# An adaLN transformer block on one core: the row of maxima is sent ahead of the third batch's stacking, and the first batch's second norm moves into the prologue

**Profile.** One profiled execution on the slowest core, in us unless ns is written; L12 is line 12 of the kernel. 1 busy time (PEld: TensorE's weight loads), 2 busy tenths in 40 slices (PEclk: granted clock), 3 DMA queues, 4 the chain that ended last, 5 costly groups with the idle time before them and its releaser, 6 DMA issues. The chain is left out here.

```text
span 1283.9 us, 26860 instructions
## 1 busy us (share of the span) xinstructions
PE 1218.9 (95%) x9908; PEld 807.8 (63%) x9908; DVE 998.2 (78%) x1802; ACT 678.4 (53%) x1249; POOL 628.8 (49%) x705
## 2 busy tenths in 40 slices
PE   6749999999999999889999999999999999998997
PEld 5327777777777776665666666566656656665655
DVE  6858888888888886455557778977987897789888
ACT  5557777777777766443444444434534353453342
POOL 4425555565566555444445343335335333536785
PEclk9979999999999999999999999999999999999999
DMA  7422222222222320010001000100010003000122
GB/s 212 150 64 73 77 74 78 76 76 71 73 71 72 113 73 25 9 50 1 1 1 50 1 2 1 51 1 1 1 50 1 1 2 115 1 1 25 58 91 91
DMA packets 81987, 63.68 MB, mean 50 GB/s; under 512 B 7328, under 2 KB 76864, under 8 KB 81728
## 3 DMA queue, kind: packets, MB, share of 16 engines
q1 hardware_dynamic: 81856, 61.95, 16.5%
HBM read 44.99 MB, written 16.81 MB: 48 GB/s over the span
## 5 line engine op out<-in xcount | busy, mean ns | idle before, releaser
L1756 PE MATMUL bank<-h2h,gu_h 128*128 128x256 f16 (+1 forms) x640 | 190.4, 298 | 3.3 <-DVE hT L1591 3.0
L789 POOL TENSOR_TENSOR kst<-q,qst 128x512 f16<-128x512 f32 x80 | 93.2, 1165 | 198.5 <-ACT qst L1160 198.5
L1756 PE MATMUL bank<-h2h,gu_l 128*128 128x256 f16 (+1 forms) x640 | 189.3, 296 | 0.0
L1756 PE MATMUL bank<-h2l,gu_h 128*128 128x256 f16 (+1 forms) x640 | 189.2, 296 | 0.0
L2238 PE MATMUL bank<-dn_h,qst 128*128 128x256 f16 x640 | 174.5, 273 | 1.7 <-DVE acc L1565 1.6
L2238 PE MATMUL bank<-dn_h,kst 128*128 128x256 f16 x640 | 174.4, 273 | 0.0
L2238 PE MATMUL bank<-dn_l,qst 128*128 128x256 f16 x640 | 174.4, 273 | 0.0
L1391 DVE TENSOR_REDUCE mx<-bank 128x8 f32<-128x2048 f32 x64 | 146.3, 2286 | 14.9 <-PE bank L1828 14.6
L1197 ACT ACTIVATE prob<-bank 128x512 f32<-128x512 f32 x80 | 47.9, 598 | 197.6 <-PE bank L2181 197.6
L789 POOL TENSOR_TENSOR kst<-hT,qst 128x512 f16<-128x512 f32 x80 | 94.3, 1178 | 114.0 <-ACT qst L1160 113.8
L879 ACT ACTIVATE prob<-bank 128x2048 f32<-128x2048 f32 x64 | 120.1, 1877 | 55.0 <-PE bank L1852 55.0
(11 more groups left out here) (246 smaller groups left out, 3259.0 us busy)
## 6 DMA issues: line engine op xcount, KB each, us to landing
qst<-q_scratch SPq DMA_DIRECT2D x96, 64.0 KB, 3.0
kst<-k_scratch SPq DMA_DIRECT2D x96, 64.0 KB, 3.0
xa<-in_x SPq DMA_DIRECT2D x16, 256.0 KB, 2.8
staged<-in_gate_t SPq DMA_DIRECT2D x8, 512.0 KB, 4.1
staged<-in_up_t SPq DMA_DIRECT2D x8, 512.0 KB, 5.2
staged<-in_down_t SPq DMA_DIRECT2D x8, 512.0 KB, 6.1
xr<-in_x SPq DMA_DIRECT2D x16, 256.0 KB, 2.7
residual<-xr SPq DMA_DIRECT2D x16, 256.0 KB, 2.2
```

Source lines behind the costliest of these rows:

```text
L789: pool.tensor_tensor(hidw_l[:, j, tokens], hf[half], hidw_h[:, j, tokens], ALU.subtract).then_inc(s["hidw_lo"], 1)
L1756: mm = pe.matmul(dst, w, a, start=(i == 0), stop=(i == len(terms) - 1))
```

**Timings so far.**

- time, median of 3 runs: 1285.07 us (1284.53 to 1285.08)
- profiled execution: 1285.72 us, span 1283.9 us
- TensorE (PE) busy: 1218.9 us, 95%
- VectorE (DVE) busy: 998.2 us, 78%
- ScalarE (ACT) busy: 678.4 us, 53%
- GpSimd (POOL) busy: 628.8 us, 49%
- PE busy from 64 to 96 us: 15.62 of 32 us, mean granted clock 0.73
- PE busy from 96 to 128 us: 31.86 of 32 us, mean granted clock 1.00

**Task.**

```python
h = layernorm(x) * (1 + ca) + sa
x = x + ga * attention(h)            # 16 batches of 256 tokens, 16 heads of 16
h = layernorm(x) * (1 + cb) + sb     # the second norm
w = top_p(softmax(h @ router_w.T))   # 8 experts, all of them computed
for e in range(8):
    out += (silu(h @ gate_w[e].T) * (h @ up_w[e].T)) @ down_w[e].T * w[:, e:e+1]
x = x + gb * out
```

**Modification.** It reorders work; nothing is added to or taken from the computation. In the DMA queue the second batch's row of maxima goes ahead of the third batch's twelve stacking DMAs. In the prologue VectorE takes the second batch's last maxima ahead of the first batch's projection, and TensorE issues the projection behind that batch's last scores; ScalarE's order follows. The first batch's second norm, its transposes and its split into `h2h` and `h2l` move from iteration 3 into the end of the prologue. Its eight gate/up pieces run in slots 0 to 7 of iteration 3, not in slots 2 to 7 of iteration 3 and slots 0 and 1 of iteration 4, which are left without a piece.

```diff
@@ -284,6 +284,10 @@
 
         def piece_of(c, slot):
 
+            if first_time(c, 3):
+                return (c.at(-3), slot)
+            if first_time(c, 4) and slot < 2:
+                return (c.at(-5), slot)
             return (c.at(-3), slot - 2) if slot >= 2 else (c.at(-4), slot + 6)
 
         def early_bank(c, slot):
@@ -494,8 +498,8 @@
                 load_next(1)
                 write_queries(third)
                 write_keys(third)
+                write_maxima(second)
                 stack(third)
-                write_maxima(second)
                 store_residual(first)
 
             def load_next(e):
@@ -610,6 +614,12 @@
                     pool.tensor_tensor(ties[:, :, :, :], before[:, :, :, :], rp[:, :, :].unsqueeze(2).to_broadcast([P, TT, E, E]),
                                        ALU.mult).then_inc(s["weighed_ready"], 1)
 
+            def feed_forward_low(b):
+
+                wait(pool, s["h2h_ready"], b.n + 1)
+                pool.tensor_tensor(h2l[:, :, bass.ds(S * b.n, S)], h2T[:, :, :], h2h[:, :, bass.ds(S * b.n, S)],
+                                   ALU.subtract).then_inc(s["h2l_ready"], 1)
+
             def queries_low(b):
 
                 wait(pool, s["qh_ready"], b.n + 1)
@@ -648,10 +658,8 @@
                 hidden_low(b1, 7)
                 hidden_low(q, 0)
                 divided(b2, 0)
-                if b3.real:
-                    wait(pool, s["h2h_ready"], b3.n + 1)
-                    pool.tensor_tensor(h2l[:, :, bass.ds(S * b3.n, S)], h2T[:, :, :], h2h[:, :, bass.ds(S * b3.n, S)],
-                                       ALU.subtract).then_inc(s["h2l_ready"], 1)
+                if b3.real and not first_time(b3, 0):
+                    feed_forward_low(b3)
                 if ahead.real:
                     inverse_deviation(mv1, ve1, rs1, nb1, 1, ahead.n)
 
@@ -700,6 +708,7 @@
                 residual(first)
                 inverse_deviation(mv2, ve2, rs2, nb2, 2, 0)
                 input_low(fourth)
+                feed_forward_low(first)
 
             first_batches()
             run_stage_one(iteration)
@@ -930,6 +939,17 @@
                 wait(act, s["sc_done"], GROUPS * b.n - GROUPS)
                 wait(act, s["scr_written"], 64 * b.n - 64)
                 act.activation(kh[:, b.par, :, :], k32[:, :, :], ACT.Copy).then_inc(s["kh_ready"], 1)
+
+            def feed_forward_input(b):
+
+                wait(act, s["t2_done"], b.n + 1)
+                wait(act, s["h2l_ready"], b.n)
+                if b.n == 0:
+                    act.wait_ge(s["modv_ready"], 4)
+                    act.wait_ge(s["gates_ready"], 2)
+                modulated(h2T, misc[1], 1, b.n, "h2T_ready")
+                wait(act, s["h2T_ready"], 2 * (b.n + 1))
+                act.activation(h2h[:, :, bass.ds(S * b.n, S)], h2T[:, :, :], ACT.Copy).then_inc(s["h2h_ready"], 1)
 
             def first_high():
 
@@ -994,22 +1014,24 @@
                 exponentials_of(first, 2)
                 input_high(third)
                 exponentials_of(first, 3)
-                attention_high(first, 0)
                 values(second)
                 normalise(xn1, rs1, nb1, 1, xa[:, 1, :, :], 3)
+                attention_high(first, 0)
                 queries(third)
                 queries_high(third)
                 keys(third)
                 attention_high(first, 1)
                 keys_high(third)
-                values(third)
                 for j in range(IJ):
                     split_piece(1, j)
-                split_dn(1, 1)
+                values(third)
                 exponentials_of(second, 0)
                 input_turned(fourth)
+                normalise(xn2, rs2, nb2, 2, xr[:, 0, :, :], 0)
                 input_high(fourth)
+                feed_forward_input(first)
                 exponentials_of(second, 1)
+                split_dn(1, 1)
 
             def iteration(q):
                 ahead, b1, b2, b3, b4 = q.at(1), q.at(-1), q.at(-2), q.at(-3), q.at(-4)
@@ -1028,20 +1050,11 @@
                 hidden_high(b1, 6)
                 hidden_high(b1, 7)
                 tanh_piece(q, 0)
-                if b3.real:
-                    if first_time(b3, 0):
-                        act.wait_ge(s["gates_ready"], 2)
+                if b3.real and not first_time(b3, 0):
                     normalise(xn2, rs2, nb2, 2, xr[:, b3.par, :, :], b3.n)
                 hidden_high(q, 0)
-                if b3.real:
-
-                    wait(act, s["t2_done"], b3.n + 1)
-                    wait(act, s["h2l_ready"], b3.n)
-                    if first_time(b3, 0):
-                        act.wait_ge(s["modv_ready"], 4)
-                    modulated(h2T, misc[1], 1, b3.n, "h2T_ready")
-                    wait(act, s["h2T_ready"], 2 * (b3.n + 1))
-                    act.activation(h2h[:, :, bass.ds(S * b3.n, S)], h2T[:, :, :], ACT.Copy).then_inc(s["h2h_ready"], 1)
+                if b3.real and not first_time(b3, 0):
+                    feed_forward_input(b3)
                 if q.real:
                     queries(q)
 
@@ -1466,8 +1479,8 @@
                 maxima_of(first, 1)
                 modulation(1)
                 maxima_of(first, 2)
+                maxima_of(first, 3)
                 queries_spread(second)
-                maxima_of(first, 3)
                 maxima_kept(first, 5)
                 maxima_of(second, 0)
                 input_statistics(third)
@@ -1479,18 +1492,18 @@
                         turned(first, 0)
                     split_gu(0, j + 1, j)
                 split_dn(0, 0)
-                turned_back(first, third, 0)
                 split_weights(1, wo_l, wop32, wo_h)
                 split_weights(2, wr_l, wr32, wr_h)
                 output_bias()
+                maxima_of(second, 1)
+                turned_back(first, third, 0)
                 turned(first, 1)
-                maxima_of(second, 1)
+                maxima_of(second, 2)
                 turned_back(first, third, 1)
-                maxima_of(second, 2)
                 queries_spread(third)
+                maxima_of(second, 3)
                 dve.wait_ge(s["bov_ready"], 1)
                 projected(first)
-                maxima_of(second, 3)
                 maxima_kept(second, 5)
                 maxima_of(third, 0)
                 residual_statistics(first)
@@ -1981,25 +1994,26 @@
                 value_bias_out()
                 scores_transposed_of(first, 3)
                 weighted_values(third, 2)
+
+                pe.wait_ge(s["exp_done"], GROUPS)
+                scores_of(second, 1)
                 weighted_values(third, 3)
-
-                scores_of(second, 1)
                 pe.wait_ge(s["hh_ready"], 3)
                 pe.wait_ge(s["hl_ready"], 3)
                 pe.wait_ge(s["v_ready"], 2 * TT)
                 query_or_key(third, 0)
+                scores_of(second, 2)
                 query_or_key(third, 1)
-                scores_of(second, 2)
+                scores_of(second, 3)
                 pe.wait_ge(s["k32_ready"], 6)
                 pe.wait_ge(s["wsplit_l"], 5)
                 projection(first)
-                scores_of(second, 3)
-                pe.wait_ge(s["q32_ready"], 6)
-                value(third)
                 pe.wait_ge(s["max_done"], 2 * GROUPS)
                 pe.wait_ge(s["bov_ready"], 1)
                 maxima_turned(second, 5)
                 scores_of(third, 0)
+                pe.wait_ge(s["q32_ready"], 6)
+                value(third)
                 pe.wait_ge(s["xn1_ready"], 4 * TT)
                 pe.wait_ge(s["proj_ready"], 1)
                 transpose_tiles(7, xn1, "t1_done")
@@ -2007,6 +2021,9 @@
                 scores_transposed_of(second, 0)
                 pe.wait_ge(s["exp_done"], GROUPS + 1)
                 scores_of(third, 1)
+                pe.wait_ge(s["xn2_ready"], TT)
+                pe.wait_ge(s["hT_ready"], 8)
+                transpose_tiles(7, xn2, "t2_done")
                 pe.wait_ge(s["max_done"], 2 * GROUPS + 2)
                 scores_transposed_of(second, 1)
 
@@ -2103,7 +2120,8 @@
                 gate_up_piece(q, 0)
                 weighted_values(q, 0)
                 weighted_values(q, 1)
-                ln2_transposed()
+                if not first_time(q, 3):
+                    ln2_transposed()
                 q_or_k(0)
 
                 scores_transposed(q, 1)
```

**Estimate beforehand.** No engine was the limit at the prologue's end: TensorE waited 9.10 us for a DMA with the second batch's row of maxima. 6.2 + 1.3 - 0.5 + 0.5 = 7.5 us gained gave 1277.6 us, range 1274.8 to 1280.6.

**After the run.** About level: a run takes 0.41% less time than it did.

The kernel takes 1279.74 us after the change (median of 6 runs, 1279.19 to 1280.21) against 1284.89 us before (median of 6, 1282.82 to 1287.95): 0.9959 of the time, 95% interval 0.9948 to 0.9970, so it is faster by about 5.2 us. The profiled execution took 1280.05 us, span 1278.2 us; TensorE's busy time hardly differs (1218.1 us after).

What follows compares the result with a forecast made beforehand.

Steps and rivals of the forecast that it cites:

- the row being ready sooner: End of prologue, VectorE: second batch's last maxima no longer wait for the first batch's projection; estimated 1.3 us gained.
- the largest term: End of prologue, DMA queue: second batch's row of maxima, sent ahead of the third batch's stacking, takes 6.2 us off the path.
- the term of the moved pieces: Iterations 3 and 4: 2.6 us of pieces move, router waits nearly cancel, transposes leaving iteration 3 give some 0.5 us.
- The loss on ScalarE: End of prologue: second batch's second exponentials queue behind the second norm on ScalarE; estimated 0.5 us lost.
- The shift: After the changed iterations: TensorE is nearly full, so the 7.5 us gained lasts to the end.
- strongest contrary case: Prologue, iterations 3 and 4: row gains 6.2 us, norm costs 3.5, pieces take 5.3; 1287.7 us, chance of slower 0.03.

**Why the prediction was right, and which of its steps missed.**

The forecast was 1277.6 us, 7.5 us faster, from four terms: 6.2 us for a row of maxima that no longer waits behind twelve other DMAs, 1.3 us for the row being ready sooner, 0.5 us lost to a longer queue on ScalarE, and about 0.5 us gained in the iterations. The kernel became 5.2 us faster. Two of the four terms missed: the row was ready no sooner, and the iterations lost 1.0 us; the queue gave a little more than forecast. The time, 1279.74 us, lies within the range of 1274.8 to 1280.6 us because the largest term held and the range was 5.8 us wide.

**The main cause is the order of the DMA queue, and it was forecast well.** TensorE stood still for 9.10 us because one queue issued twelve stacking DMAs, 5.57 us of issuing, ahead of the two DMAs of 4 KB with the row that TensorE needed next. With the row first, the time from the row being ready to the transposed scores fell from 9.56 to 2.92 us, that is by 6.6 us. With only this order of the queue changed in the kernel before, the time fell from 1285.03 to 1277.41 us (ratio 0.9946, 0.9933 to 0.9959); with only this undone in the changed kernel it was 1287.89 us, more than before (ratio 1.0018, 1.0008 to 1.0029). So the one line is the whole gain, and the rest of the change costs 2 to 3 us by the medians. The move also saved 0.4 us that the prediction had no term for: before, TensorE came out of the long wait at a granted clock of 0.50 and took 3.01 us from these transposed scores to its next scores (70.63 to 73.64); after, at 1.00, it took 2.58 us (64.03 to 66.61). On issuing, the Trainium skill ("DMA: Bandwidth & Descriptors", section "Issuing engines are not separate DMA queues") calls the sequencer's time to initiate a DMA "usually small relative to the DMA itself". The trace of the kernel before agrees for a single one: a stacking DMA took 0.32 to 0.43 us to issue here, and such a DMA had landed after 3.0 us (median of the whole trace). Twelve in a row add up, though: their 5.57 us were more than the 3.40 us from the row's own issue to TensorE's next step.

**The row being ready sooner was right within its stage and gave nothing in all.** Counted from the first batch's last transposed scores, the row was ready after 13.95 us, not 16.13. But these scores themselves came 2.22 us later (47.16, not 44.94; 0.45 us of it stood already at the first scores, 18.14 and not 17.69, where nothing had been moved yet), and the row was ready at 61.11 us, not 61.07. The prediction took the part ahead of the wait as unchanged. It wasn't: on VectorE the first batch's last maxima were swapped ahead of spreading the second batch's queries, which makes the first batch's row ready at 30.41 us, not 32.61, but its two DMAs are issued at 34.46 (34.20 before), behind eight loads of output weights and one of input in the same queue. This is the pattern of the main cause once more; no run moved these loads. TensorE idled 5.38 us in one piece, ahead of these scores, and did the next steps, from 38 to 41 us, at a granted clock of 0.50, where it had 1.00 before. How much of the 2.2 us the swap caused stays open: with it undone the time was 1278.19 us, 1.6 us less than with the full change, but the trace of that kernel still has the scores late (28.68 us after the first scores, against 27.25 before and 29.02 with the full change), with stretches at a low clock. That trace gives the swap 0.3 us, but it is of the slowest of five executions (1279.61 us), and all three traces with the swap are late (28.85 to 29.28 us) where the two with the old order of the prologue are not (27.25 and 27.08).

**The step that failed outright is the term of the moved pieces.** The forecast was that moving two gate/up pieces from iteration 4 to iteration 3 nearly cancels: 2.6 us moved, one wait of 1.20 us filled in iteration 3, the same wait opened in iteration 4, and 0.5 us gained by the transposes that leave. Iteration 3 became 1.47 us longer, against 0.9 by the forecast (2.64 - 1.20 - 0.5). In these two traces the difference of 0.5 us is about what the clock makes, which the forecast left out of its sum: the first piece ran at 0.50 and took 2.67 us (73.69 to 76.36), where one at 1.00 takes 1.32, while the weighted values behind it ended at the higher clock and took 2.21 us, not 3.00. Iteration 4 became only 0.46 us shorter, against 1.4 (2.64 - 1.20). The pieces taken out there had hidden two waits, not one: with TensorE free sooner, the transposes of the second norm wait 1.25 us for ScalarE's normalising, and the router then waits 1.20 us for the split of the norm. These transposes start 3.51 us into the iteration now, 3.61 before: the norm's chain, not TensorE's work, sets the time there, and 2.45 of the 2.62 us removed became idle time. With the norm and the pieces put back, and all else as in the full change, the kernel took 1278.13 us, 1.6 us less than with the full change by the medians, each of its five runs below the fastest of the full change, and iterations 3 and 4 took 61.26 us, not 62.10.

**The loss on ScalarE was sized well.** The second exponentials queue behind the second norm; with the norm taken out of their way, the distance from the second batch's first transposed scores to iteration 3 fell from 9.11 to 8.39 us, by 0.7 against the 0.5 forecast. With the queue's order alone changed it was 8.61 us, 0.5 below the full change.

**The shift lasted to the end, as forecast.** From the start of iteration 5 to the end of the span the kernel took 1143.15 us before (1283.9 - 140.75) and 1142.96 us after (1278.2 - 135.24). Between the two traces, the queue's order gains 6.6 us, iterations 3 and 4 lose 1.0 us, and the prologue ahead of the row gives near zero.

The prediction's strongest contrary case, 1287.7 us, had the second norm hold up the prologue by 3.5 us and both moved pieces run at half clock. The norm cost 0.5 to 0.7 us, and only the first piece ran at half clock (the second took 1.32 us, 80.46 to 81.78).

**What to carry to other kernels.**

Where an engine waits for a small transfer, look at when its data was ready and when it was issued: where other issues of the same queue fill the gap, changing their order is cheap to try. Here reordering the producers brought nothing while that gap stood (1287.89 us against 1285.03). Before work is moved out of a full stage, find what that work hides: if a chain of other engines ends at the same place, its removal can turn into a wait, as 2.45 of 2.62 us did here. In a change of several parts, try each part alone; here one line alone was by the medians better than the whole.

**What the runs showed of the hardware.**

The granted clock of the same stretch of program can differ between executions. From 38 to 45 us the kernel before ran at 1.00 (2.4 GHz). The changed kernel with the swap on VectorE undone has the same order of instructions up to there; its windows from 38 to 41 and from 41 to 45 us have means of 0.66 and 0.83, so part of each was spent at the lower level, and its first batch came 1.4 us later (28.68 against 27.25 us after the first scores). Its wait just ahead of that was 2.56 us, against 1.42. The full change was at 0.50 (1.2 GHz), the lower of the two levels, from 38 to 41 us, after an idle time of 5.38 us.

The Trainium skill ("TensorE: Matmul & The Clock Gate", section "Part 1: The HAM clock gate") says that the default state is throttled and that activity releases it; the changed kernel's trace agrees, with 0.50 after that idle time and 1.00 from 43 us on, when TensorE had been busy since 38 us. Differences of 1 to 2 us between kernels with gaps like these should not be read from one trace of each.
